# Turning layer 0's normalised contexts on VectorE and by DMA in place of TensorE transposes

### What does this kernel compute?

```python
h = max(layernorm(x), 0)                      # x: 64 x 128 x 384
for l in range(2):
    m_left, m_right = h @ W_left[l].T, h @ W_right[l].T
    u_left, u_right = (h @ m_left.T) / temper, (h @ m_right.T) / temper   # rows i, columns j
    u = u_left * adj_tri + u_left * diag_mask + u_right * swapaxes(adj_tri, 1, 2)
    e = exp(u) * adj
    attention = e / (sum(e, axis=2) + 1e-10)
    ctx = attention @ (h @ W_lin[l].T + b_lin[l])
    h = relu(layer_norm(ctx, ln_a[l], ln_b[l]))
out = x + h
```

### What does the change do?

The 24 transposes go, with their PSUM reads. VectorE's transpose instead turns each 32x32 square of `z` in place of its own 32 partitions, into `z_blocks`; 16 DMAs for each group (10 from SyncE's queue, 6 from GpSimd's) carry the squares to the partitions they belong to, in `hT_full`; ScalarE reads `hT_full` for the high half and then writes it in full in place, all after `exponent_high(t, 0)`; VectorE's subtraction follows `linear_sum(t, 2)`. On VectorE `project(t, early + 1)` moves from before `context_scale` to behind the squares. Layer 1's first block takes its low `hT` half last.

```diff
+        z_blocks = sb("z_blocks", [128, BLOCKED, GROUP, SQUARE])      # SQUARE 32, BLOCKED 12, SIDES 4
+        def moved(b_in_run):
+            return b_in_run.rearrange("p (s b q) -> p s b q", s=SIDES, b=GROUP)
+        def columns(by_batch):
+            return by_batch.rearrange("p (b s q) -> p s b q", b=GROUP, s=SIDES)
+        def move_out(side, f):
+            return hT_full[f * SQUARE:(f + 1) * SQUARE, :, side * 128:(side + 1) * 128]
+        def move_in(side, f):
+            return z_blocks[side * SQUARE:(side + 1) * SQUARE].rearrange(
+                "p (c f) b q -> p f c (b q)", c=CH)[:, f]
 # SyncE; GpSimd has the same behind context_std for MOVES_POOL
+            for g in range(GROUPS):
+                sp.wait_ge(z_blocked, GROUP * (g + 1))
+                if g:
+                    sp.wait_ge(zturn_lo, CH * g)
+                for side, f in MOVES_SP:
+                    sp.dma_start(move_out(side, f), move_in(side, f)).then_inc(z_moved_sp, 16)
 # TensorE
-                for ws, hs in PASSES:
+                for ws, hs in LATE_LOW if layer and k == 0 else PASSES:
-                        if b == 1 and layer_of(t - 1) == 0:
-                            pe.wait_ge(zturn_full, CH * group_of(t - 1) + 2)
-                    if layer_of(t - 1) == 0 and k >= 3 + early:
-                        z_turn(group_of(t - 1), k - 3 - early)
                 linear(t, 0)
-                if t == 1:
-                    z_turn(group_of(t - 1), 1)
                 scores(t, 0)
-                if layer_of(t - 1) == 0:
-                    z_turn(group_of(t - 1), CH - 1)
 # ScalarE
+            def z_turn_high(g, c):
+                act.wait_ge(z_moved_sp, 16 * len(MOVES_SP) * (g + 1))
+                act.wait_ge(z_moved_pool, 16 * len(MOVES_POOL) * (g + 1))
+                act.activation(columns(hT[g][HI][:, c, :]), moved(hT_full[:, c]), ACT.Relu, bias=b_col[:, c:c + 1],
                                scale=a_col[:, c:c + 1]).then_inc(zturn_hi, 1)
+            def z_turn_full(g, c):
+                act.wait_ge(zturn_hi, CH * g + c + 1)
+                act.activation(hT_full[:, c], hT_full[:, c], ACT.Relu, bias=b_col[:, c:c + 1],
                                scale=a_col[:, c:c + 1]).then_inc(zturn_full, 1)
                 exponent_high(t, 0)
+                for c in range(CH):
+                    z_turn_high(t - 1, c)
+                for c in range(CH):
+                    z_turn_full(t - 1, c)
                 exponent(t, 1)
 # VectorE
+            def z_block(g, b):
+                if b < 2:
+                    dve.wait_ge(ctx_normed_act, 2 * g + b + 1)
+                else:
+                    dve.wait_ge(ctx_normed_dve, 2 * g + b - 1)
+                if g:
+                    dve.wait_ge(z_moved_sp, 16 * len(MOVES_SP) * g)
+                    dve.wait_ge(z_moved_pool, 16 * len(MOVES_POOL) * g)
+                dve.transpose(z_blocks[:, :, b, :], z[g][:, b, :].rearrange("p (j q) -> p j q", q=SQUARE)
+                              ).then_inc(z_blocked, 1)
                 context_moments(t - 1, 0, GROUP)
-                project(t, early + 1)
                 context_scale(t - 1, 0, GROUP, t)
                 context_shift(t - 1, 0, GROUP, t)
                 for b in range(2, GROUP):
                     normalise(t - 1, b)
+                for b in (2, 3, 0, 1):
+                    z_block(t - 1, b)
+                project(t, early + 1)
                 weight(t + 3)
...
                 linear_sum(t, 2)
+                for c in range(CH):
+                    z_turn(t - 1, c)
+                linear_sum(t, 3)
                 exponent_mask(t, 1)
-                linear_sum(t, 3)
```

More of the change, by code:

```diff
@@ L29, in adj_gnn_kernel @@
     WARM = 10
+    SQUARE = 32
+    SIDES = 128 // SQUARE
+    BLOCKED = H // SQUARE
     HI, LO = 0, 1
     PASSES = ((HI, HI), (HI, LO), (LO, HI))
-    WEIGHTS_LAST = ((HI, HI), (LO, HI), (HI, LO))
+    LATE_LOW = ((HI, HI), (LO, HI), (HI, LO))
     LEFT, RIGHT, LIN = range(3)
@@ L154, in x_turn_bank @@
             return bank[:, (TURN_BANK, 0, 1, 2)[b] if g == 0 else TURN_BANK]
-        def z_turn_bank(c):
-            return bank[:, 4 if c == 1 else TURN_BANK]
+        def moved(b_in_run):
+            return b_in_run.rearrange("p (s b q) -> p s b q", s=SIDES, b=GROUP)
+        def columns(by_batch):
+            return by_batch.rearrange("p (b s q) -> p s b q", b=GROUP, s=SIDES)
         x0_loaded = sems("x0_loaded", GROUP)
@@ L224, in adj_gnn_kernel @@
         ctx_normed_dve = sem("ctx_normed_dve")
-        zturn_mm = sem("zturn_mm")
+        z_blocked = sem("z_blocked")
+        z_moved_sp = sem("z_moved_sp")
+        z_moved_pool = sem("z_moved_pool")
         zturn_hi = sem("zturn_hi")
@@ L249, in adj_gnn_kernel @@
         STORES = len(OUT_PARTS) + 4
+        MOVES_SP = ((0, 0), (0, 1), (0, 2), (0, 3), (1, 0), (1, 1), (1, 2), (1, 3), (2, 0), (2, 1))
+        MOVES_POOL = ((3, 0), (3, 1), (3, 2), (3, 3), (2, 2), (2, 3))
+        def move_out(side, f):
[3 more added lines that the diff above has]
+                "p (c f) b q -> p f c (b q)", c=CH)[:, f]
         def half_columns(half):
@@ L326, in x_turn @@
                 mm.then_inc(xturn_mm, 1)
[L328 to L343, removed]
             def wait_hT(t, half, b=None):
@@ L533, in context @@
                         pe.wait_ge(score_sum, PAIRS * t + b - 1)
-                for i, (es, ls) in enumerate(WEIGHTS_LAST if (t, b) == (LAST, GROUP - 1) else PASSES):
+                for i, (es, ls) in enumerate(LATE_LOW if (t, b) == (LAST, GROUP - 1) else PASSES):
                     if i == 0:
@@ L654, in x_normalise @@
                                scale=x_rstd[:, 1, b:b + 1]).then_inc(x_normed, 1)
-            def z_turn(g, c):
-                act.wait_ge(zturn_mm, CH * g + c + 1)
-                act.activation(hT[g][HI][:, c, :], z_turn_bank(c), ACT.Relu, bias=b_col[:, c:c + 1],
+            def z_turn_high(g, c):
+                act.wait_ge(z_moved_sp, 16 * len(MOVES_SP) * (g + 1))
+                act.wait_ge(z_moved_pool, 16 * len(MOVES_POOL) * (g + 1))
+                act.activation(columns(hT[g][HI][:, c, :]), moved(hT_full[:, c]), ACT.Relu, bias=b_col[:, c:c + 1],
                                scale=a_col[:, c:c + 1]).then_inc(zturn_hi, 1)
-                if g:
-                    act.wait_ge(zturn_lo, CH * (g - 1) + c + 1)
-                act.activation(hT_full[:, c], z_turn_bank(c), ACT.Relu, bias=b_col[:, c:c + 1],
+            def z_turn_full(g, c):
+                act.wait_ge(zturn_hi, CH * g + c + 1)
+                act.activation(hT_full[:, c], hT_full[:, c], ACT.Relu, bias=b_col[:, c:c + 1],
                                scale=a_col[:, c:c + 1]).then_inc(zturn_full, 1)
@@ L772, in _ @@
                     project(t, k)
[L773 to L776, removed]
                 linear(t, 0)
@@ L899, in z_turn @@
                 dve.wait_ge(zturn_full, CH * g + c + 1)
-                dve.tensor_tensor(hT[g][LO][:, c, :], hT_full[:, c], hT[g][HI][:, c, :].bitcast(f32),
-                                  ALU.subtract).then_inc(zturn_lo, 1)
+                dve.tensor_tensor(columns(hT[g][LO][:, c, :]), moved(hT_full[:, c]),
+                                  columns(hT[g][HI][:, c, :].bitcast(f32)), ALU.subtract).then_inc(zturn_lo, 1)
             def project(t, k, first=0, end=GROUP):
@@ L1306, in _ @@
                 context_std(t, 0, GROUP)
+                pool.wait_ge(z_blocked, GROUP * (t + 1))
+                if t:
+                    pool.wait_ge(zturn_lo, CH * t)
+                for side, f in MOVES_POOL:
+                    pool.dma_start(move_out(side, f), move_in(side, f)).then_inc(z_moved_pool, 16)
             context_std(LAST - 1, 0, 2)
```

### Where does the old version spend its time?

The page is one execution under the profiler, slowest core; times in us unless marked ns, Lnnn a source line. Parts: engine busy times, 40 slices in busy tenths (PEclk is TensorE's granted clock), DMA queues, the critical chain, the costliest instruction groups (busy, mean ns, idle before and its releaser), DMA issues.

```text
span 121.6 us, 1895 instructions; the slowest of 8 cores (120.4 to 121.6 us)
## 1 busy us (share of the span) xinstructions
PE 113.3 (93%) x675; PEld 102.8 (84%) x675; DVE 93.3 (77%) x224; ACT 62.6 (51%) x132; POOL 12.7 (10%) x31
## 2 busy tenths in 40 slices
PE   6887999999999999999999999999999999999910
PEld 6856888878988888999988888999999999999700
DVE  0676587999976668776699989664977989778882
ACT  4142448495946515665454649636465414544650
POOL 6045000000000020000000030000002200022071
PEclk9999999999999999999999999999999999999995
DMA  3999967987810000000000000000000030300303
GB/s 99 149 262 263 341 175 162 280 122 135 258 49 3 5 0 0 0 0 0 0 5 0 0 0 0 0 0 5 0 0 3 0 129 5 129 0 0 129 0 129
DMA packets 8472, 8.63 MB, mean 71 GB/s; under 512 B 1296, under 2 KB 8464, under 8 KB 8464
## 3 DMA queue, kind: packets, MB, share of 16 engines
q1 hardware_dynamic: 8176, 8.33, 26.7%
q10 hardware_dynamic: 288, 0.20, 0.5%
HBM read 6.95 MB, written 1.57 MB: 70 GB/s over the span
## 4 chain that ended last, share of the span: by engine, by line
PE 85%; DMA 6%; DVE 2%; SPq 2%; issue 1%; POOL 1%; ACT 0%; DVEq 0%; ACTq 0%
PE bank L374 41%; PE bank L416 17%; PE bank L474 14%; PE bank L544 7%; DMA w_raw<-_L_gnn_W_lin_turned_dram 6%; PE bank L424 2%; PE bank L341 2%; PE bank L324 2%; SPq L262 1%; SPq L270 1%; DVE bank L1048 1%; POOL c_root L1278 0%; DVE bank L1037 0%; DVE z L885 0%; DVE w L858 0%
## 5 line engine op out<-in xcount | busy, mean ns | idle before, releaser
L374 PE MATMUL bank<-hT,w 128*128 128x512 f32 (+1 forms) x270 | 53.4, 350 | 0.0
L374 PEld LDWEIGHTS bank<-hT,w 128*128 128x128 f32 x270 | 43.3, 188 | 6.3
L669 ACT ACTIVATE nT<-bank 128x512 fp32r<-128x512 f32 (+1 forms) x30 | 15.2, 511 | 15.9 <-PE bank L374 15.8
L416 PE MATMUL bank<-w,hT 128*128 128x384 f32 x117 | 22.4, 340 | 0.0
L906 DVE TENSOR_TENSOR nT<-bank,nT 128x512 fp32r<-128x512 f32 (+1 forms) x30 | 17.2, 578 | 4.6 <-ACT nT L669 4.1
L416 PEld LDWEIGHTS bank<-w,hT 128*128 128x128 f32 x117 | 19.9, 188 | 0.2 <-ACT hT L623 0.2
L474 PE MATMUL bank<-nT,hT 128*128 128x256 f32 x144 | 18.5, 284 | 0.0
L474 PEld LDWEIGHTS bank<-nT,hT 128*128 128x128 f32 x144 | 18.0, 191 | 0.0
L675 ACT ACTIVATE h_lin<-lin_full 128x384 fp32r<-128x384 f32 x15 | 7.8, 525 | 8.4 <-DVE lin_full L912 8.2
L544 PE MATMUL bank<-h_lin,expT 128*128 128x386 f32 (+1 forms) x48 | 10.2, 342 | 0.2 <-ACT h_lin L680 0.2
L912 DVE TENSOR_TENSOR lin_full<-bank,bias_row 128x384 f32<-128x384 f32 x15 | 8.2, 550 | 1.9 <-PE bank L416 1.9
(11 more groups left out here) (87 smaller groups left out, 123.0 us busy)
## 6 DMA issues: line engine op xcount, KB each, us to landing
x_in<-in_x_dram SPq DMA_DIRECT2D x8, 192.0 KB, 8.1
w_raw<-in_L_gnn_W_left_dram SPq DMA_DIRECT2D x2, 576.0 KB, 8.8
w_raw<-in_L_gnn_W_right_dram SPq DMA_DIRECT2D x2, 576.0 KB, 10.6
out_dram<-z SPq DMA_DIRECT2D x3, 384.0 KB, 2.5
w_raw<-_L_gnn_W_lin_turned_dram SPq DMA_DIRECT2D x3, 192.0 KB, 5.8
w_raw<-_L_gnn_W_lin_turned_dram SPq DMA_DIRECT2D x1, 576.0 KB, 12.3
adjT<-in_adj_turned_dram SPq DMA_DIRECT2D x2, 256.0 KB, 6.8
adj_in<-in_adj_dram SPq DMA_DIRECT2D x2, 256.0 KB, 8.6
```

What stands on the lines that cost most here:

```text
L374: mm = pe.matmul(project_bank(k, first, end), w[ws][:, layer, m, o, c * 128:(c + 1) * 128], hT[g][hs][:, o, first * S:end * S], start=(i = ...
L416: mm = pe.matmul(linear_bank(t, b)[:, 0:H], hT[g][hs][:, c, b * S:(b + 1) * S], w[ws][:, layer, LIN, c, :], start=(i == 0 and not own_bias ...
L669: act.activation(nT[HI][:, c, first:end, m, :], project_bank(k, first, end).rearrange("p (b i) -> p b i", i=S), ACT.Copy).then_inc(project ...
```

### How fast was the old version?

| | before |
|---|---|
| time, median of 3 runs | 123.81 us (123.19 to 124.26) |
| span of the profiled execution, slowest core (no time of its own is listed for it) | 121.6 us (cores 120.4 to 121.6) |
| TensorE matmul busy | 113.3 us, 93% |
| VectorE busy | 93.3 us, 77% |
| ScalarE busy | 62.6 us, 51% |
| GpSimd busy | 12.7 us, 10% |
| chain that ended last | TensorE 85%, DMA 6%, VectorE 2% |
| granted TensorE clock, mean over the span | 0.987 |

### What did the forecast say?

TensorE, busy 93% of the span, was taken to set the time. Transposes returned -2.15, waits +2.2, +1.5, +2.2 and +0.5 made +4.2 us: 128.0 us, between 125.2 and 131.5, slower by over 1% at 0.82.

### Did it help?

Run time went up by 4.1%.

| | before | after |
|---|---|---|
| time, median of 5 runs | 123.33 us (123.19 to 124.26) | 128.67 us (127.98 to 130.49) |
| ratio of the means | 1 | 1.0408, 95% interval 1.0352 to 1.0463 |
| span of the profiled execution (slowest core) | 121.6 us | 127.4 us |

The account below looks back on a forecast made before the run.

Parts of the forecast that it names:

- The transposes are worth 2.15 us: On TensorE: one group of four transposes holds it 0.36 us, so removing six groups gives back 2.15 us.
- A pass of VectorE that turns one context's 32x32 squares costs 0.5 us: On VectorE: estimated 0.5 us for each 32x32 turn, from another pass over 128x384 in SBUF taking 0.42 us.
- the sum: Whole kernel: -2.15 + 2.2 + 1.5 + 2.2 + 0.5 = +4.2 us.
- Stand in turn 2: Before block 5: TensorE stands 2.2 us for block 2's late subtraction, plus about as much from VectorE's sliding tail.
- Scores of turn 1 wait 1.5 us: Turn 1: four turns delay low halves of blocks 4 and 5 to about 52.3 and 52.9 us; 1.5 us more.
- Turn 3 loses 0.5 us: Last turn: perhaps 0.5 us lost as the turned contexts wait and VectorE's work slides.
- The moves land in time: DMAs carrying the squares: expected to land in time, with no term of their own in the forecast.
- The slide: VectorE's tail of turn 1 slides about 2 us into turn 2; the stall there grows by about as much.
- The direct part: Turn 2, before block 5: squares and late subtraction end at about 75.95 us, so TensorE stands 2.2 us.
- The strongest way to the other side: Squares and tail slide so little that stalls stay under 2.15 us, giving 123 us; within 1% had chance 0.11.

### Why was the prediction right, and which of its steps missed?

The forecast was 128.0 us against 123.8, slower; measured were 128.67 against 123.33, ratio 1.0408. Direction and size came out, the size partly by luck: a cost that was left out stood in for others taken too high. (Each ratio given here for a variant is to the kernel before, run again beside it.)

**The main cause** is a stand of TensorE, an idle stretch, in turn 2, ahead of the sixth projection block: 3.65 us, waiting for VectorE to subtract the low half of the third block, which frees a PSUM bank. The change put that subtraction behind the normalisation and four passes of 32x32 squares, and lengthened what VectorE has to finish first. Adding the squares and the late subtraction alone to the kernel before, transposes kept and nothing moved, already gave a stand of 1.45 us and a ratio of 1.016; taking 3.1 us of centring out of VectorE's queue at the end of the turn before cut the changed kernel's stand to 1.28 us and its ratio to 1.010; taking out the 32 moves left the stand at 3.61 us and did not make the kernel faster (ratio 1.048, interval 1.040 to 1.057).

Step by step:

- *The transposes are worth 2.15 us.* This was read from start to start on TensorE, six groups of 0.36 us. The one core that kept its clock bears it out: -2.15 plus the waits it shows, about 1.0 in turn 1's scores, 0.3 at turn 2's first block, 3.64 ahead of the sixth, 0.7 in turn 3, make 3.5 us, and its last products come 3.53 us later than before.
- *A pass of VectorE that turns one context's 32x32 squares costs 0.5 us.* Four took 1.95 us, where the sum had put 2.1. The estimate came from another pass over 128x384 in SBUF. The Trainium skill ("VectorE: DVE Perf Modes", section "The three transpose paths") says that this engine turns 32x32 blocks only. No run here tests that; the 32 moves of this kernel carry out what is left of the turn.
- *Stand in turn 2: 2.2 us direct, from the squares and the late subtraction, and as much again from VectorE's work at the end of turn 1 sliding into turn 2, 4.4 in all.* 3.64 was measured. The slide was sized well: the low half of turn 2's first block came 7.75 us after that block began instead of 5.74, 2.0 us more. The direct part came out smaller: with squares and late subtraction added to the kernel before the stand was 1.45 us, or 1.8 counting the 0.36 us of transposes that ran ahead of it there. TensorE's own wait of 0.3 us at the first block takes a little off as well.
- *Scores of turn 1 wait 1.5 us.* The waits were worth about 1.0 us on the core that kept its clock: three of the 18 products went ahead of the wait.
- *Turn 3 loses 0.5 us.* It was 0.7 us, the wait for the subtracted low half of the turned contexts, and the same wait took 0.3 us at the start of turn 2, which the sum did not have.
- *The moves land in time.* Nearly: on the slowest core ScalarE took up their tile in turn 1 0.45 us after its pass before had begun, against 0.31 us with the moves left out, so the last one came about 0.14 us late.
- **The step that missed: the sum had no term for the clock.** On seven of eight cores TensorE's granted clock fell from 2.4 to 1.2 GHz, in the stand or after the sixth block had begun, and stayed there for part or all of that block; from 77 to 82 us it read 0.50 on the slowest core and 1.00 on the one that kept it. On the slowest the block took 4.00 us against 2.19 on the one that kept its clock, and the linear product after it 2.11 against 1.57: 2.35 us more in all. As the slowest core is the kernel's time, this is part of the measured 5 us. Filling the same stand with 17 unused products kept the granted clock at 1.00 on all eight cores, brought the block back to 2.20 us on the slowest, and drew the spans of the cores together, from 124.6 to 127.4 us to 123.8 to 124.4; the ratio was 1.032 (1.026 to 1.038) instead of 1.041 (1.035 to 1.046). The Trainium skill says that the array's clock is gated by how busy TensorE has lately been ("TensorE: Matmul & The Clock Gate", Part 1); the clock of 1.00 behind the filled stand agrees.

So waits and transposes give +3.5 us where +4.2 was forecast. The rest of the 5.0 us that the ratio amounts to, about 1.5, is put down to the clock; the filled stand took 1.1 us of it back by the ratios, whose intervals overlap, so the clock's share of the time is less sure than its 2.35 us on one core. The strongest way to the other side, in which the stands stay below the 2.15 us returned, came nearest with the centring left out: stand 1.28 us, ratio still 1.010, because the other waits, in turn 1, at the start of turn 2 and in turn 3, remain.

Putting the subtraction back in its old place alone did not cure it. The stand moved to the first linear product, 2.01 us for a weight half that is next behind the squares, and the ratio was 1.029 (1.026 to 1.032). What counts is the length of VectorE's queue between two things TensorE waits for; one operation's place in it was worth 1.2%.

### What carries over to other kernels?

Work taken off the engine that sets the time is worth only its start-to-start time there, here 0.36 us for four transposes; what replaces it must be traced along the other engine's queue to the next thing that the first engine waits for, and from there back along the queue, here into the end of the turn before, where each microsecond gained came off TensorE's stand (2.37 us for 2.37). An idle stretch in the queue ends this search only if it hangs on something else: VectorE's 1.17 us of waiting ahead of the normalisation were for GpSimd's root, which VectorE's own statistics had started, and the gain passed straight through them. Price a new idle stretch of TensorE at its length plus a possible stretch at half clock behind it, and look at the cores one by one: the one that kept its clock tells the two apart.

### What did the runs show of the hardware that was not expected?

- Whether a core's granted clock falls with a stand (an idle stretch of TensorE) differs from core to core of one execution. With a stand of 3.6 us it fell on seven of eight, in the changed kernel and again without its moves; with 2.4 us (squares shrunk) on three; with 2.0 us (subtraction back) on two; with 1.45 us (squares and subtraction added to the kernel before) and 1.28 us (no centring) on none. Each is one profiled execution. For the same stand the cost went from nothing to 2.35 us, and the time is the slowest core's.
- The moves of 48 KB take SyncE 0.6 us each to issue and land 2.1 us later: ten in a row kept its queue at it for 6.5 us (49.3 to 55.2 us for the first and last start in turn 1). The tile view of `z_blocks` in that stretch:

```profile
L326 SPq DMA_DIRECT2D hT_full<-z_blocks x10: 590/599/712, 49.3 to 55.2; - x10
...
DMA to landing us min/median/max: 1.9/2.1/2.4
```

Durations are in ns (least, median, most). The last of them landed about when ScalarE took up the tile, at 57.11 us, 0.14 us later than it could have without the moves: there was no margin left in turn 1, and had ScalarE come sooner it would have waited longer.
